# Token-stack transposes and small products moved from the 264-column block to between the 456-column products

## The edit

Before, the transpose of tile `t` stood behind matmul group 2 and its small product behind group 5 of `first_block(t + 1)`, and those of tile `t + 1` behind groups 1 and 3 of `P1`. After, `first_block` is plain; `P1` holds the transpose of `t` (behind its group 0), the small product of `t` (2) and the transpose of `t + 1` (3), and `P6` the small product of `t + 1` (1). A group is three matmuls. Nothing is added or left out, and the programs of the other engines are the same.

```diff
-            def first_block(t, between=()):
+            def first_block(t):
...
-                    for after, step in between:
-                        if i == after:
-                            step()
                 ins.then_inc(s_first, 1)
...
                 first_block(t)
-                first_block(t + 1, between=[(2, lambda: transpose_stack(t)), (5, lambda: first_stack_product(t))])
+                first_block(t + 1)
                 if b:
                     pe.wait_ge(s_c11, b)
-                product(b, P1, A_BANK, True, between=[(1, lambda: transpose_stack(t + 1)), (3, lambda: first_stack_product(t + 1))])
+                product(b, P1, A_BANK, True, between=[(0, lambda: transpose_stack(t)), (2, lambda: first_stack_product(t)),
+                                                      (3, lambda: transpose_stack(t + 1))])
                 if b:
                     pe.wait_ge(s_c22, b)
-                product(b, P6, B_BANK, True)
+                product(b, P6, B_BANK, True, between=[(1, lambda: first_stack_product(t + 1))])
```

## The program it belongs to

```python
# first layer, per batch b
base  = einsum('bsi,oi->bso', x, weight) + bias
low   = einsum('bsi,bri->bsr', x, lora_a[adapter_id])
y     = base + scale * einsum('bsr,bor->bso', low, lora_b[adapter_id])
# second layer
logits = einsum('bsd,ed->bse', y, gate_w)
w, sel = top_k(logits, 2); w = softmax(w)
w_full = sum(one_hot(sel, 8) * w[..., None], axis=2)
low    = einsum('bsd,erd->ebsr', y, lora_A)
out    = x + einsum('bsd,od->bso', y, base_w) + base_b \
           + 2.0 * einsum('ebsr,eor,bse->bso', low, lora_B, w_full)
```

## Baseline

| | |
|---|---|
| time, median of 3 | 356.69 us (356.3 to 357.36) |
| profiled execution: its time, its span | 354.33 us, 352.6 us |
| PE busy | 341.5 us (97%), 1934 matmuls |
| PEld busy | 315.3 us (89%) |
| DVE busy | 212.0 us (60%) |
| ACT, POOL busy | 101.8 us (29%), 94.5 us (27%) |
| chain that ended last | PE 96%, DVE 2%, DMA 1% |
| granted clock of PE | 9 (90% or more) in all 40 slices |

### Profiler output for the unedited kernel

The page is one execution under the profiler, slowest core; times in us unless marked ns, Lnnn a source line. Parts: engine busy times, 40 slices in busy tenths (PEclk is TensorE's granted clock), DMA queues, the critical chain, the costliest instruction groups (busy, mean ns, idle before and its releaser), DMA issues.

```text
span 352.6 us, 5175 instructions
## 1 busy us (share of the span) xinstructions
PE 341.5 (97%) x1934; PEld 315.3 (89%) x1934; DVE 212.0 (60%) x544; ACT 101.8 (29%) x231; POOL 94.5 (27%) x101
## 2 busy tenths in 40 slices
PE   5999999999999969999999999999999999999996
PEld 4899999999999969999999999899999999999995
DVE  2997888976954268347455554654753843834722
ACT  4654103142233223412323222321322331341110
POOL 3001574713408470500500320130050050050000
PEclk9999999999999999999999999999999999999999
DMA  7861288273160695061042033024024016003002
GB/s 228 268 225 60 78 292 338 100 282 135 59 217 5 225 415 223 33 175 57 33 132 100 36 104 126 28 92 147 0 91 175 0 53 212 0 35 112 2 33 86
DMA packets 17564, 44.20 MB, mean 125 GB/s; under 512 B 2051, under 2 KB 8579, under 8 KB 17284
## 3 DMA queue, kind: packets, MB, share of 16 engines
q1 hardware_dynamic: 17540, 43.88, 35.6%
HBM read 27.54 MB, written 16.64 MB: 125 GB/s over the span
## 4 chain that ended last, share of the span: by engine, by line
PE 96%; DVE 2%; DMA 1%; issue 0%; ACT 0%; SPq 0%; DVEq 0%
PE ps L997 40%; PE ps L918 25%; PE ps L950 12%; PE ps L909 8%; PE ps L978 7%; PE ps L962 3%; DVE s L240 1%; DMA wf_raw<-wf 1%; PE ps L974 0%; PE ps L927 0%; PE ps L959 0%; DVE o_sb L847 0%; DVE tmp L733 0%; DVE late L240 0%; ACT late L237 0%
## 5 line engine op out<-in xcount | busy, mean ns | idle before, releaser
L918 PE MATMUL ps<-wf_hl,wc_hl 128*128 128x456 f32 (+1 forms) x504 | 89.4, 339 | 0.0
L918 PEld LDWEIGHTS ps<-wf_hl,wc_hl 128*128 128x128 f32 x504 | 82.7, 188 | 6.4
L950 PE MATMUL ps<-g,x 128*128 128x264 f32 x384 | 49.8, 285 | 0.0
L950 PEld LDWEIGHTS ps<-g,x 128*128 128x128 f32 x384 | 48.6, 188 | 0.3
L997 PE MATMUL ps<-back,s 128*128 128x456 f32 x192 | 45.2, 370 | 0.0
L997 PEld LDWEIGHTS ps<-back,s 128*128 128x128 f32 x192 | 35.5, 188 | 3.5
L663 DVE SCALAR_TENSOR_TENSOR bsum<-wf_hl,bc,bsum 128x456 f32<-128x456 f32 (+1 forms) x48 | 35.6, 786 | 0.5 <-DVE tmp L734 0.2
L997 PE MATMUL ps<-back,x 128*128 128x456 f32 x144 | 33.8, 370 | 0.0
L909 PE MATMUL ps<-wf_hl,wc_hl 128*128 128x456 f32 (+1 forms) x144 | 27.7, 356 | 4.3 <-ACT wf_hl L237 4.3
L237 ACT ACTIVATE s<-x_raw 128x512 fp32r<-128x512 f32 x32 | 19.2, 628 | 42.1 <-PE ps L997 23.3
L978 PE MATMUL ps<-wc_hl,lw_hl 128*128 128x456 f32 (+1 forms) x144 | 31.3, 335 | 0.0
(11 more groups left out here) (98 smaller groups left out, 430.3 us busy)
## 6 DMA issues: line engine op xcount, KB each, us to landing
x_raw<-xT SPq DMA_DIRECT2D x8, 1024.0 KB, 5.7
back<-t_dram SPq DMA_DIRECT2D x7, 912.0 KB, 8.3
t_dram<-stg SPq DMA_DIRECT2D x2, 2280.0 KB, 8.9
out<-o_sb SPq DMA_DIRECT2D x16, 284.0 KB, 2.1
wf_raw<-wf SPq DMA_DIRECT2D x7, 580.0 KB, 5.1
out<-o_sb SPq DMA_DIRECT2D x16, 228.0 KB, 2.4
wc_raw<-wc SPq DMA_DIRECT2D x6, 512.0 KB, 3.9
t_dram<-stg SPq DMA_DIRECT2D x2, 912.0 KB, 6.4
```

The lines of the kernel that those rows point to most:

```text
L918: ins = pe.matmul(block_sums(q, b), wc_hl[q % 2][:, a, k * P:(k + 1) * P], wf_moving[b][:, m, k, :], start=(k == 0 and n == 0), stop=(k == ...
L950: ins = pe.matmul(ps[CONV_BANK[h]][:, 0:CW], x[:, 2 * h + i % 2, a, i // 2, :], g[:, m, i, :], start=(i == 0 and n == 0), stop=False, skip ...
```

## Forecast, written ahead of the run

The prediction took PE to set the end, with the chain 96% PE. A 5.6 us loss in batches 1 to 6 less a 1.5 us first-batch gain made it about 4.1 us slower: 360.8 us, range 358.6 to 362.2.

## Timing with the edit

The edit cost 1.3% of the run time.

| | before | after |
|---|---|---|
| time, median | 357.02 us (356.3 to 357.68, 4 runs) | 361.76 us (360.3 to 362.67, 4 runs) |
| ratio | | 1.0127, 95% interval 1.0088 to 1.0167 |
| profiled execution: its time, its span | 354.33 us, 352.6 us | 361.25 us, 359.5 us |

What follows compares the result with a forecast made beforehand.

Steps and rivals of the forecast that it cites:

- The small operations cost PE the same in either place: Third batch on PE: four small operations cost 0.45 us, 0.11 each; moving them saves PE next to nothing.
- A wait of 0.94 us in batches 1 to 6: Expert products on PE wait for VectorE's late split: new wait of 0.94 us per batch, 5.6 us together.
- as forecast (1.55): Third batch on VectorE: routing starts at about 189.45, 1.55 us later, behind tile t's later small product.
- the forecast had put 0.17 there: Third batch: split for first expert products ends at 198.86, PE begins them at about 199.03.
- A gain of 1.5 us in the first batch: First batch: DVE chain holds expert products until about 140.75 instead of 142.24, leaving a gain of 1.5 us.
- The idle time ahead of the first transpose: First batch on PE: 2.4 us of work fall into the 3.21 us idle for the token stack.
- the forecast let VectorE's chain be set by routing alone: First batch: the same DVE chain, now from 131.07, holds the expert products until about 140.75.
- The forecast of 4.1: Whole kernel: 5.6 us lost less 1.5 gained, about 4.1 us slower, 360.8 us; chance of slower 0.80.

## Looking back

### Why the prediction was right in sum, and off in two terms

**Main cause.** PE needs, for its first expert products, a split that stands on VectorE behind tile t's routing and three splits of the next batch's x. The change let tile t's small product, whose result routing reads, come behind nine matmuls of P1: routing started 2.30 us after P1's first matmul instead of 0.52. Counted from the batch's first matmul, the small product began 2.59 us later. Before, its result would have let routing start 1.05 us sooner (an estimate: 186.53 plus the 0.32 us seen after, against 187.90), but routing came behind VectorE's step for the other tile's token stack. That slack was used up, and the other 1.54 us delayed routing. The delay ran through VectorE's whole sequence, whose end had 0.66 us to spare before (197.43 against 198.09 us in the third batch), and each of batches 1 to 6 took 28.70 us instead of 27.92, 6 x 0.78 = 4.7 us. With nothing changed but the needed split put ahead of the three x splits in these batches, the period was 27.95 us and the time 355.89 us, that of the kernel before. With the small product of the changed kernel 0.62 us earlier, the period was 0.63 us shorter (28.07 us). With tile t's transpose and small product alone put back in the plain block, the time was 356.97 us, against 356.59 of the kernel before.

The Trainium skill states, in "TensorE: Matmul & The Clock Gate", section "Architectural detail: the array is 16× 32×32, not 1× 128×128", that ScalarE's and VectorE's queues are strictly first in, first out. The trace agrees: the split's input was ready at 200.16 us and it started at 201.44, behind the x splits.

**The small operations cost PE the same in either place** (forecast: 0.11 us each, nothing saved). Right: with the waits of batches 1 to 6 gone, the period with all of them between 456-column matmuls was 27.95 us, against 27.92.

**A wait of 0.94 us in batches 1 to 6** (forecast 5.6 us in sum). The mechanism was right, the size too large: 0.78 us, 4.7 in sum. Routing started 1.54 us later relative to the batch's first matmul, as forecast (1.55). Past that point VectorE was 0.15 us faster than the sum: 0.06 up to the x splits, 0.09 because the next split starts before the record of the third x split ends. PE began 0.06 us after the split; the forecast had put 0.17 there, which no run shows. So the expert products began 0.66 us later in the batch, and another 0.11 us was lost behind them.

**A gain of 1.5 us in the first batch.** This term missed: it was between 0.4 and 0.5 us. At full clock the first batch took 31.39 us before and 30.91 with the changed program of PE (later batches reordered on VectorE); with a stretch at the fallen clock, 32.94 with tile t's two operations put back and 32.53 after. The idle time ahead of the first transpose did fall by 2.4 us, as forecast, from 3.21 to 0.80. What failed is the step behind it: the forecast let VectorE's chain be set by routing alone. But ScalarE, in its own program order, splits three parts of the next x ahead of the weighted tile, and that x landed 16.9 us after the first plain block began, against 15.8 before. VectorE idled 1.03 us for ScalarE's first split of it, and PE 1.72 us for the weighted tile, so that PE's idle time fell only from 3.21 to 0.80 + 1.72 us. With ScalarE's and VectorE's splits of the weighted tile put ahead of those of x in that batch, it took 29.00 us: 2.4 us of the idle time were to be had. The 1.1 us by which x landed later is as much as the forecast missed by, but no profile has the changed program of PE together with the early landing, so that share is not shown.

**The sum.** 4.7 less 0.45 is about 4.2 us; the medians differ by 4.74, the interval of the ratio means 3.1 to 6.0 us. The forecast of 4.1 came near by luck: two misses, 0.9 too much loss and 1.1 too much gain, cancelled.

**The clock, and why the two profiles differ by more.** The profiled spans differ by 6.9 us. Of this, 1.6 (32.53 less 30.91 us for the first batch) is a stretch at a granted clock of 0.50, which the profile before doesn't have; but with tile t's two operations put back, the old wait of 3.22 us was followed by such a stretch. Of 44 further executions of the kernel before, seven had a mean granted clock of 1.0 (354.29 to 355.79 us), and the others 0.988 to 0.995 (355.68 to 358.37 us); the four of the changed kernel had 0.994 to 0.998. So the profile of before shows an execution without the fall that most have, and the fall can be only a small part of the change's loss. Another 1.1 us lies ahead of the first batch, in code that is the same; there the eight profiles spread from 121.95 to 123.62 us until the first plain block begins.

**What stays open.** The x of the second batch, which the first batch's splits wait for, took 8.4 us to land in the profiles of the kernel before and of the changed one with tile t's two operations put back, and 9.5 us or more in the other six, one of them with PE's program unchanged. What sets it was not tried, nor what sets the time ahead of the first plain block.

### What to carry to other kernels

When work is moved on the busiest engine at equal cost, follow what it releases: here 0.45 us of small operations set the start of a VectorE sequence of some 9.5 us, whose end had 0.66 us to spare. Count the slack where the sequence comes back, in each engine's program order, and put the operation that the critical engine waits for ahead of work for the next batch; with that order the same change gained 4.4 us (352.21 against 356.59 us), of which 2.4 are idle time of the first batch. Compare the period of a steady stage first: a single pair of profiles can differ by as much elsewhere, in code that didn't change.

### What the runs showed of the hardware

One idle time of 3.2 us on PE had both outcomes: the granted clock stayed at 1.00 behind it in the profile before, and fell to 0.50 about 1 us behind it, for some 3 us, with tile t's two operations put back. A pause of 0.80 followed by one of 1.72 us, 12 us later, was followed by 3.4 us at 0.50 in the run after; where only the later batches were reordered, pauses of 0.80 and 1.64 us were followed by none. The Trainium skill, in "TensorE: Matmul & The Clock Gate", section "What's actually happening", calls the clock's warm-up at the start of a kernel run-variable. These profiles show a variation between executions too, in the fall behind idle time in the middle of a kernel: granted clock 1.00 or 0.50 behind one idle time of 3.2 us. A wait on PE thus costs its own length in some executions and about 1.6 us more in others.
